# Second layer's first products of a graph network on one core: issue points of the transfers, order of weight parts, dot products and bias additions

**Profiler page.** One profiled execution on the slowest core, in us unless ns is written; L12 is line 12 of the kernel. 1 busy time (PEld: TensorE's weight loads), 2 busy tenths in 40 slices (PEclk: granted clock), 3 DMA queues, 4 the chain that ended last, 5 costly groups with the idle time before them and its releaser, 6 DMA issues.

```text
span 1272.3 us, 21106 instructions
## 1 busy us (share of the span) xinstructions
PE 1111.1 (87%) x8043; PEld 925.0 (73%) x8043; DVE 1040.3 (82%) x1738; ACT 652.5 (51%) x1080; POOL 158.9 (12%) x156
## 2 busy tenths in 40 slices
PE   4778766898888898869788999999979999999996
PEld 1344454666666666569788989999968888888885
DVE  7987369999999999878797269999988766257874
ACT  0323597999999999822220036676742221223332
POOL 3000000000000000010342001111240005330111
PEclk9998967999999999989898999999989999999998
DMA  3000112202021120263305541020305003435121
GB/s 131 1 26 37 60 45 81 82 1 82 1 82 36 47 78 11 66 211 130 112 10 176 184 141 41 1 75 2 133 17 183 30 28 115 157 118 201 63 72 47
DMA packets 39860, 98.95 MB, mean 78 GB/s; under 512 B 4468, under 2 KB 17148, under 8 KB 39766
## 3 DMA queue, kind: packets, MB, share of 16 engines
q1 hardware_dynamic: 39766, 97.66, 22.4%
HBM read 70.74 MB, written 26.90 MB: 77 GB/s over the span
## 4 chain that ended last, share of the span: by engine, by line
DVE 39%; PE 39%; issue 14%; ACT 4%; DVEq 2%; DMA 1%; POOL 0%; SPq 0%; POOLq 0%; ACTq 0%
DVE R L1489 13%; PE psum L963 13%; PE psum L882 10%; PE psum L991 8%; DVE R L1477 5%; DVE R L1627 5%; DVE R L1617 5%; DVE R L1584 3%; PE psum L777 2%; DVE LC L1352 2%; DVE et_lo L1644 1%; PE psum L944 1%; PE psum L677 1%; DVE LC L1353 1%; ACT LC L1097 1%
## 5 line engine op out<-in xcount | busy, mean ns | idle before, releaser
L818 PE MATMUL psum<-ident,R 128*128 128x128 f32 (+3 forms) x1200 | 157.3, 279 | 54.7 <-ACT R L1112 54.1
L818 PEld LDWEIGHTS psum<-ident,R 128*128 128x128 f32 (+3 forms) x1200 | 127.5, 142 | 96.4 <-ACT R L1112 81.8
L1489 DVE CUSTOM_DVE_ANT_0 R<-R,LC 128x1250 f32<-128x1250 f32 x120 | 176.3, 1471 | 0.0
L1112 ACT ACTIVATE R<-R,row_max 128x1250 f32<-128x1250 f32 x120 | 161.0, 1342 | 6.4 <-DVE row_max L1489 3.9
L882 PE MATMUL psum<-w_hi,x1T_hi 128*128 128x256 f32 (+1 forms) x480 | 138.0, 288 | 18.1 <-DVE colbuf L1596 7.9
L832 PE MATMUL psum<-R 128*64 128x256 f32 (+3 forms) x1200 | 148.3, 386 | 0.4 <-ACT R L1128 0.4
L1128 ACT COPY R<-psum 128x1280 f32<-128x1280 f32 x120 | 142.9, 1191 | 0.8 <-PE psum L818 0.5
L882 PE MATMUL psum<-w_lo,x1T_hi 128*128 128x256 f32 (+1 forms) x480 | 136.6, 285 | 0.0
L882 PE MATMUL psum<-w_hi,x1T_lo 128*128 128x256 f32 (+1 forms) x480 | 136.5, 284 | 0.0
L1910 POOL TENSOR_TENSOR rstd<-rstd,minus_half 128x1 f32<-128x1 f32 (+1 forms) x40 | 30.8, 770 | 753.0 <-DVE rstd L1502 753.0
L1477 DVE SCALAR_TENSOR_TENSOR R<-R 128x1250 f32<-128x1250 f32 x80 | 122.8, 1534 | 0.9 <-DMA R<-rows_spill 0.9
(11 more groups left out here) (220 smaller groups left out, 2668.3 us busy)
## 6 DMA issues: line engine op xcount, KB each, us to landing
R<-rows_spill SPq DMA_DIRECT2D x20, 625.0 KB, 5.2
rowbuf<-rows_spill SPq DMA_DIRECT2D x14, 625.0 KB, 5.2
lc_spill<-LC SPq DMA_DIRECT2D x9, 625.0 KB
LC<-lc_spill SPq DMA_DIRECT2D x9, 625.0 KB, 6.7
res_spill<-colbuf SPq DMA_DIRECT2D x36, 128.0 KB, 2.5
R<-res_spill SPq DMA_DIRECT2D x9, 512.0 KB, 3.4
R<-in_x_dram SPq DMA_DIRECT2D x1, 3456.0 KB
res_spill<-R SPq DMA_DIRECT2D x9, 384.0 KB
```

Of the source, the lines that this page charges most:

```text
L818: last = e.transpose(turn0[r % 2][0:m, s, 0:n_dst], ring[0:n_dst, r % RING0, s * P:s * P + m], ident[0:n_dst, 0:n_dst])
L1112: e.activation(ring[0:m, r % RING0, :], ring[0:m, r % RING0, :], ACT.Exp, bias=row_max[0:m, r % RING:r % RING + 1], scale=-1.0, accum_out= ...
L1489: e.tensor_tensor_reduce(slot, slot, LC[0:m, i, :], 1.0, MIN_CEILING, ALU.add, ALU.min, row_max[0:m, r % RING:r % RING + 1]).then_inc(S.le ...
```

**Starting point.**

| What | Value |
|---|---|
| Time, median of 3 | 1272.73 us |
| The profiled execution's own time | 1274.06 us |
| Its span in the profile | 1272.3 us |
| TensorE busy | 1111.1 us (87%) |
| VectorE busy | 1040.3 us (82%) |
| ScalarE busy | 652.5 us (51%) |
| GpSimd busy | 158.9 us (12%) |
| Granted TensorE clock, mean | 0.962 |
| First and last matmul of the 80 steps start | 554.8 and 751.8 us |

**Computes.**

```python
def gat_conv(x, edge_index, W, a_src, a_dst, bias, heads, out_ch, concat):
    xl = (x @ W).reshape(n, heads, out_ch)
    alpha_src = jnp.einsum('nhc,hc->nh', xl, a_src)
    alpha_dst = jnp.einsum('nhc,hc->nh', xl, a_dst)
    e = leaky_relu(alpha_src[src] + alpha_dst[dst], 0.2)
    e = exp(e - segment_max(e, dst)[dst])
    alpha = e / (segment_sum(e, dst)[dst] + 1e-16)
    out = segment_sum(xl[src] * alpha[:, :, None], dst)
    out = out.reshape(n, heads * out_ch) if concat else out.mean(axis=1)
    return out + bias

x1 = _layernorm(x + _L0_gnn_ref(x, ...))   # 12 heads of 64, one set of weights
h = layer_norm(gat_conv(x1, W1, a_src1, a_dst1, b1, 4, 256, True), g1, be1)
h1 = relu(h) + (x1 @ Wr1 + br1)            # 4 heads of 256; one self loop more per node
h = layer_norm(gat_conv(h1, W2, a_src2, a_dst2, b2, 1, 768, False), g2, be2) + (h1 @ Wr2 + br2)
out = _layernorm(x1 + h)
```

**Modification.**

- The first products start in another place: TensorE turns the first normalised tile ahead of the last unit of the first attention (`use0`, `turn_agg0`), and ScalarE splits weight blocks 2, 1, 0 in that order ahead of that unit's copies.
- The `x0` buffers are given out by a table: transfers 3, 4 and 5 reuse the first three buffers as these come free, and only transfers 6 and 7 go to places that the last unit's end opens. Weight block 1 is loaded with block 2, block 0 after the last but one turn.
- VectorE normalises tile 0 before it sums tile 1. The rest of weight block 3 comes ahead of all dot products, that of block 4 after ten of them; 24 dot products come before step 40's `add_br1`, the other 16 between steps 40 and 50. The additions to the diagonal of `LC` go behind steps 52 to 61.
- The rest of weight block 1 goes from GpSimd to VectorE, and GpSimd's 40 biases wait until all dot products are done.
- The ten stores of `LC` go from every fourth of the last 40 steps to every second of the last 20. The score rows pass through one buffer instead of two, and their read for head 0 is issued two tile pairs later.

```diff
-        b1_b = view(rows_flat, 0, [HC])
+        b1_b = view(rows_flat, 2 * N - HC, [HC])
-        rowsT1 = view(rows_flat, 0, [2, N], F32, H1)
+        rowsT1 = view(rows_flat, 0, [N], F32, H1)
+        x0_slot = [0, 1, 2, 0, 1, 2] + [3, 4] + [t % X0 for t in range(2 * NT - 8)]
-        rest_after1 = {9: 3, 19: 4, 45: 5, 48: 6, 55: 7}
+        rest_after1 = {45: 5, 51: 6, 58: 7}
+        DOTS1_EARLY, LC1_FROM = 24, 52
+        dots_after1 = {p: 1 + p % 2 for p in range(XLS1, XLS1 + 11)}
...
@@ sync_program
             load_w1(2)
-            e.wait_ge(S.turned0, ROWS0)
+            load_w1(1)
+            load_x0(3)
+            load_x0(4)
+            e.wait_ge(S.turned0, ROWS0 - 1)
             load_w1(0)
-            load_w1(1)
-            for t in range(X0 - X0_LATE, X0 + 4):
-                load_x0(t)
...
-                if order1[p] == (BLOCKS1 - 2, 1):
+                if order1[p] == (BLOCKS1 - 2, 3):
                     e.wait_ge(S.rows_out, 4 * 16)
+                    e.wait_ge(S.xl1_b1, XLS1)
                     load_row1(0)
                 store_res1(p)
-                if (p - XLS1) % 4 == 3:
-                    i = (p - XLS1) // 4
-                    if i == 0:
-                        e.wait_ge(S.lc1, 2 * NT)
+                if p >= BLOCKS1 * NT - 2 * NT and p % 2:
+                    i = (p - (BLOCKS1 * NT - 2 * NT)) // 2
+                    e.wait_ge(S.lc1, 2 * (i + 1))
                     e.dma_start(lc_dram[row_slice(i), :], LC[0:rows[i], i, :]).then_inc(S.lc_out, 16)
...
@@ pe_program
             turn_agg0(UNITS0 - 2)
-            use0(UNITS0 - 1, range(NT))
-            turn_agg0(UNITS0 - 1)
...
             turn_x1(0)
+            use0(UNITS0 - 1, range(NT))
+            turn_agg0(UNITS0 - 1)
             for p, step in enumerate(order1):
                 gemm1(p)
...
@@ act_program
-            split_w1(0)
-            split_w1(1)
-            keep_x1(0)
+            keep_x1(0)
+            split_w1(1)
+            split_w1(0)
+            keep_agg0(UNITS0 - 1)
+            keep_turned0(UNITS0 - 1)
...
@@ dve_program
             first_sum(0)
-            first_sum(1)
+            first_stats(0)
             first_norm(0)
             rest_w1(2)
-            rest_w1(0)
             rest_x1(0)
-            first_norm(1)
-            for i in range(2, NT):
+            rest_w1(1)
+            for i in range(1, NT):
                 first_sum(i)
-                rest_x1(i - 1)
+                if 1 < i < 4:
+                    rest_x1(i - 1)
+                first_stats(i)
+                if i == 1:
+                    rest_w1(0)
+                if i >= 4:
+                    rest_x1(i - 1)
                 first_norm(i)
             rest_x1(NT - 1)
-            for p in range(NT * WBUFS1):
+            rest_w1(WBUFS1)
+            for p in range(DOTS1_EARLY):
                 dots1(p)
-                if p in rest_after1:
-                    rest_w1(rest_after1[p])
+                if p == 9:
+                    rest_w1(WBUFS1 + 1)
...
@@ pool_program
-            norm_power(0, 0)
-            e.wait_ge(S.w1_hi, split_order1.index(POOL1) + 1)
-            e.tensor_tensor(w1_lo[POOL1][:, :, :], w1_raw[POOL1], w1_hi[POOL1][:, :, :].bitcast(F32),
-                            ALU.subtract).then_inc(S.w1_lo_pool, 1)
...
-                e.wait_ge(S.dots1, 2 * (p + 1))
...
             e.wait_ge(S.vecs1_in, 16)
+            e.wait_ge(S.dots1, 2 * XLS1)
             for p in range(XLS1):
                 add_b1(p)
```

More of the change, by code:

```diff
@@ L200, in gnn_kernel @@
         X0 = 5
+        x0_slot = [0, 1, 2, 0, 1, 2] + [3, 4] + [t % X0 for t in range(2 * NT - 8)]
+        x0_use = [x0_slot[:t].count(x0_slot[t]) for t in range(2 * NT)]
         X0_LATE = 2
@@ L211, in gnn_kernel @@
         br1_at = [3 * w1_words, RING0 * N + 3 * w1_words]
-        b1_b = view(rows_flat, 0, [HC])
+        b1_b = view(rows_flat, 2 * N - HC, [HC])
         xl1 = view(R2, 0, [NT, H1, C1])
         h_buf = view(R2, 0, [NT, HC])
-        a1_b = [view(colbuf, b * 2 * C1, [2, C1]) for b in range(3)]
+        a1_b = [view(colbuf, 0, [2, C1])] + [view(rows_flat, b * 2 * C1, [2, C1]) for b in range(2)]
+        assert HC + 4 * C1 <= 2 * N and HC + N <= 2 * N
         br1_b = [view(R1, at, [C1]) for at in br1_at]
@@ L346, in gnn_kernel @@
         S.diag_ln, S.diag_neg, S.lc1 = (sem(n) for n in ("diag_ln", "diag_neg", "lc1"))
-        S.x1_turned, S.x1T_hi, S.x1T_lo, S.w1_hi, S.w1_lo, S.w1_lo_pool, S.gemm1, S.xl1, S.dots1, S.xl1_b1, S.res1 = (
-            sem(n) for n in ("x1_turned", "x1T_hi", "x1T_lo", "w1_hi", "w1_lo", "w1_lo_pool", "gemm1", "xl1", "dots1", "xl1_b1",
+        S.x1_turned, S.x1T_hi, S.x1T_lo, S.w1_hi, S.w1_lo, S.gemm1, S.xl1, S.dots1, S.xl1_b1, S.res1 = (
+            sem(n) for n in ("x1_turned", "x1T_hi", "x1T_lo", "w1_hi", "w1_lo", "gemm1", "xl1", "dots1", "xl1_b1",
                              "res1"))
@@ L384, in gnn_kernel @@
         ROWS1 = H1 * NT
-        order1 = [(b, i) for i in range(NT - 2) for b in (2, 0, 1)]
+        order1 = [(b, i) for i in range(NT - 2) for b in (2, 1, 0)]
         order1 += [(0, NT - 2), (1, NT - 2), (0, NT - 1), (1, NT - 1), (2, NT - 2), (2, NT - 1)]
@@ L393, in gnn_kernel @@
         turn_after1[(0, NT - 2)] = NT - 1
-        POOL1 = 1
-        split_order1 = [2, 0, 1] + list(range(WBUFS1, BLOCKS1))
-        rest_order1 = [b for b in split_order1 if b != POOL1]
+        split_order1 = [2, 1, 0] + list(range(WBUFS1, BLOCKS1))
         split_after1 = {28: 3, 31: 4, 35: 5, 48: 6, 55: 7}
-        rest_after1 = {9: 3, 19: 4, 45: 5, 48: 6, 55: 7}
+        rest_after1 = {45: 5, 51: 6, 58: 7}
+        DOTS1_EARLY, LC1_FROM = 24, 52
+        dots_after1 = {p: 1 + p % 2 for p in range(XLS1, XLS1 + 11)}
+        assert DOTS1_EARLY + sum(dots_after1.values()) >= XLS1
         def block_done1(b):
@@ L403, in x0_loaded @@
         def x0_loaded(t):
-            return S.x0_in[t % X0], 16 * (t // X0 + 1)
+            return S.x0_in[x0_slot[t]], 16 * (x0_use[t] + 1)
         def w1_loaded(b):
@@ L457, in load_x0 @@
                 i, part = divmod(t, 2)
-                if X0 - X0_LATE <= t < X0:
-                    e.wait_ge(S.used0, UNITS0)
[L460 to L464, removed]
+                b = x0_slot[t]
+                if x0_use[t]:
+                    past, past_part = divmod(max(v for v in range(t) if x0_slot[v] == b), 2)
+                    e.wait_ge(S.x0_added if past_part else S.res_added, past + 1)
+                elif b >= X0 - X0_LATE:
+                    e.wait_ge(S.used0, UNITS0)
+                e.dma_start(x0[b][0:rows[i], :],
+                            (x if part else res_dram)[row_slice(i), :]).then_inc(S.x0_in[b], 16)
             def store_x1(i):
@@ L538, in sync_program @@
                 if i == 0:
-                    e.wait_ge(S.agg_turned, UNITS0)
-                    load_a1(1)
-                    load_a1(2)
+                    for t in range(5, 9):
+                        load_x0(t)
+                if i == U:
                     load_br1(0)
@@ L544, in sync_program @@
             e.wait_ge(S.x0_added, NT)
+            load_a1(1)
+            load_a1(2)
             e.dma_start(b1_b, spread(b1)).then_inc(S.vecs1_in, 16)
@@ L551, in sync_program @@
                 if order1[p] == (H1 + 1, NT - 1):
-                    e.wait_ge(S.rowsT, 4 * NP)
                     for part in range(2):
-                        e.dma_start(rows1_dram[part], rowsT1[:, part, :]).then_inc(S.rows_out, 16)
+                        e.wait_ge(S.rowsT, 2 * NP + (part + 1) * NP)
+                        e.dma_start(rows1_dram[part], rowsT1).then_inc(S.rows_out, 16)
                 if order1[p] == (H1, 2):
@@ L874, in gemm1 @@
                 e.wait_ge(S.x1T_lo, i + 1)
[L875 to L878, removed]
+                e.wait_ge(S.w1_lo, split_order1.index(b) + 1)
                 e.wait_ge(*emptied1(p))
@@ L1148, in act_program @@
                 n, j = divmod(r, 4)
-                if r == ROWS0 - 1:
-                    split_w1(2)
                 exp0(r)
@@ L1158, in act_program @@
             keep0(ROWS0 - 1)
+            split_w1(2)
             keep_turned0(UNITS0 - 2)
-            keep_agg0(UNITS0 - 1)
-            keep_turned0(UNITS0 - 1)
             def keep_x1(i):
@@ L1288, in act_program @@
                 if step == (H1 + 1, 7):
[L1289 to L1293, removed]
+                    for part, factor in ((0, -SLOPE), (1, -1.0)):
+                        if part:
+                            e.wait_ge(S.rows_out, 3 * 16)
+                        for piece, (c, w) in enumerate(pieces):
+                            e.wait_ge(S.rows_turned, NP + piece + 1)
+                            e.mul(rowsT1[:, c:c + w], banks[piece][0:H1, 0:w], factor).then_inc(S.rowsT, 1)
             exp1(0)
@@ L1521, in first_sum @@
                 e.wait_ge(*x0_loaded(t))
-                e.tensor_tensor(tile, tile, x0[t % X0][0:m, :], ALU.add).then_inc(S.res_added, 1)
```

(50 more changed lines are left out.)

**Forecast.** TensorE was taken to bound the stretch of 80 steps, started late and stopped twice. Gains 9.5 + 5.5 + 7.9 + 4, less 3.5 and 1 for transfers, made 22.4 us: 1250 us predicted, range 1244 to 1258.

**Effect.** New time over old: 0.9841, so faster.

The changed kernel takes 1253.49 us (median of 4 runs, 1250.66 to 1256.27), against 1273.43 us (median of 4, 1272.2 to 1275.98) for the kernel before. The ratio is 0.9841, 95% interval 0.9813 to 0.9869: about 20 us less. The profiled execution took 1256.27 us, with a span of 1254.6 us.

The account below looks back on a forecast made before the run.

Parts of the forecast that it names:

- a risk: GpSimd's biases coming late, on top of slow transfers in the last 20 steps: kernel would end near 1278 us; held unlikely.
- 1 for transfers: Deduction of 1 us for transfers from the summed gain of 22.4 us.
- The start: First of the 80 steps: starts near 545.3 us instead of 554.85, block 2 being ready by then; gain 9.5 us.
- The new stop behind step 0: Turn behind step 0 waits about 3.5 us, as tile 1 is normalised only after three weight parts.
- The two stops: TensorE's waits for block 3's rest (7.6 us, some 2 stay) and the first residual addition (7.9 us, all goes).
- Slow restarts: Three TensorE restarts at half clock, 1.6 to 1.8 us each, shrink for a gain of about 4 us.
- The way to slower: Last 20 steps' 10.3 MB at 157 GB/s need 66 us, not 42; TensorE stalls 24 us; slower 0.03.

**Why the prediction was right in size and what its reasons missed.**

The kernel became 20 us faster (1273.43 to 1253.49 us) where 22.4 us had been summed up, and the time lay inside the stated range. **The main cause is that GpSimd's 40 bias additions no longer slow VectorE's 80 dot products, and cost TensorE only 1.1 us in their new place.** The dot products took 52.2 us beside the additions and 33.9 us without them. With VectorE's order of before in an otherwise changed kernel, the time is 1269.89 us with the additions beside the dot products and 1253.8 us with them behind and cut to one column: 16.1 us. With the new order it is 1264.79 us beside and 1253.49 us behind: 11.3 us.

With whole additions both parts of the change were needed. From the 1269.89 us with both undone, the new order alone took off 5.1 us (1264.79), the move behind the dot products alone 5.3 us (1264.64), and the two together 16.4 us (1253.49).

The prediction had no term for the moved additions; they came up only as a risk. That the total fits all the same is in part luck: the change held the move as well as the new order to which the forecast gave the gain, and errors of the other terms partly cancel. Between the two profiled executions the terms are 10.1 us of the earlier start, 12.8 of the two old stops and 2.6 of the clock, less 6.2 at a new stop and 1.6 later, 17.7 us in all. The forecast had 9.5, 13.4 and 4, less 3.5 at the new stop and 1 for transfers.

Point by point:

- *The start.* Forecast: first step at 545.3 us, 9.5 us earlier. Measured: 544.7 us instead of 554.8. The size is right, but most of it did not reach the end. With both VectorE's order and the place of GpSimd's additions put back, the kernel took 1269.89 us against 1274.08 us, a gain of 4.2 us; in its trace a new stop of 5.1 us follows the first step. A likely part of the late start was overlooked (about 1.7 us, not tested by a run): before, tile 0's normalisation took 2.39 us beside a weight rest on GpSimd, against 0.69 us in the changed kernel.
- *The new stop behind step 0.* Forecast: 3.5 us, as tile 1 is normalised only after three weight parts. Measured: 6.2 us, with the turn behind it at the lower clock (1.54 us; the same turn took 0.82 us before). Two terms were missing: the store of the normalised tile 0, 5.62 us to land while a weight block was being loaded, kept VectorE idle for 3.7 us (read from the trace; no run moved the store); and GpSimd's power took 2.0 us instead of 0.55 beside a weight rest on VectorE. With that rest put behind the normalisation the power took 0.55 us and the stop 4.2 us.
- *The two stops.* Forecast: 7.6 us shrink to 2 and 7.9 us vanish, because the weight rests come ahead of dot products and the residual additions behind fewer of them. Measured: 1.6 and 1.1 us. The sizes fit. For the first stop the reason holds: with the new order and the additions beside the dot products it is 1.5 us. But it is also only 2.9 us with the old order and the additions behind. For the second stop the step that gave it to VectorE's order failed: with the new order and the additions beside the dot products it is back with 10.5 us, and with the old order and the additions behind it is absent. With the additions cut to one column and behind the dot products, the old order took 1253.8 us and the new one 1252.98 us: 0.8 us, inside the spread of the runs.
- *What the order is good for after all.* With the old order and whole additions behind the dot products the kernel took 1264.64 us, since one weight rest on VectorE took 12.24 us beside GpSimd's unbroken run of additions, and TensorE stopped for 8.45 us. In the changed kernel the same rest took 1.75 us beside that run, while another instruction, the last update of the diagonal, took 6.46 us and cost TensorE 1.1 us. With only block 0's rest put later, none of the ten updates took more than 0.82 us. What decides on which instruction the hold falls, or whether it comes, is open; with whole additions behind, the old order was profiled once and the new one twice.
- *Slow restarts.* Forecast 4 us back, about 2.6 us found, since the new stop has a slow restart of its own: the stretch 545 to 555 us was granted a clock of 0.76, that is, partly 1.2 and partly 2.4 GHz. A further 1.6 us are lost behind the 3.1 us stop of the attention that follows: in 49 us around it the changed kernel was granted a clock of 0.97, the kernel before 1.00.
- *The way to slower.* It did not come: the last steps moved 293 GB/s, not the 157 GB/s feared, at a DMA share of 0.82 and with TensorE busy 26.00 of 26.00 us. VectorE waited once, 2.8 us, for a residual buffer to be stored, and TensorE did not stop for it. No run put the stores of LC back alone.

The explanation by contention agrees with a page: the Trainium skill, "SBUF — State Buffer", section "Who interferes with whom", says that a VectorE instruction with two SBUF inputs contends with a GpSimd instruction that reads SBUF. The traces agree: dot products (two SBUF inputs) took 0.95 against 0.42 us, while the residual additions, of whose two inputs one lies in PSUM, took 0.42 us beside the same GpSimd additions. The same section of the Trainium skill says that "Issue order, not op shape, decides who blocks", so either engine can be the one that waits. Here both were seen, VectorE's rest at 12.24 us and GpSimd's power at 2.0 us, issued 0.17 us behind a weight rest on VectorE. The 12.24 us span more than ten additions of 0.73 us.

**What to carry to other kernels.**

Before a stop is put down to the order of an engine's instructions, compare the durations of the same instruction over time: here 0.42 and 0.95 us alternated in a group whose mean of 0.65 looked plain, and a second engine was the cause. Moving that engine's work and reordering were worth 5 us each alone and 16 together, so look at what the moved work runs beside in its new place: one two-input VectorE instruction held there cost a stop of 8.45 us in one order and 1.1 us in the other. Placing such instructions ahead of the block or behind it is worth a try; no run here did it. And an experiment that reverts one part can bring in a cause of its own, so the total of a run decides only together with its trace.

**What the runs showed of the hardware that was not expected.**

- A VectorE `tensor_tensor` with both inputs in SBUF was held far longer than one GpSimd instruction: 12.24 us against 1.75 alone, beside GpSimd additions of 0.73 us (median) that followed each other without a gap, and it ended 1.6 us after the last of them. In the changed kernel an update of the diagonal that takes 0.25 us alone took 6.46 us, and ended 2.0 us before the last addition did. The other nine updates beside the same additions took 0.28 to 0.82 us, so the hold does not come every time.
- GpSimd's one-column power took 2.0 us instead of 0.55 when a 1.75 us VectorE instruction with two SBUF inputs had started just before it. It did so in all six profiled kernels with that order, and took 0.55 us in the one where the weight rest came behind it.
- The hold is not bound to two tensor inputs: in the kernel before, a VectorE `tensor_scalar` (the normalisation, one tensor input) took 2.39 us beside a weight rest on GpSimd, against 0.68 us in the changed kernel.
- A store of 384 KB landed in 5.62 us while a load of 768 KB was under way, against a median of 2.9 us for the 20 transfers of that tensor (2.3 to 6.1 us).
